# Scan stage: 63 block rows of the causal mask in the decay product, and a mask product of 256 columns

**Trace summary.** The page is one execution under the profiler, slowest core; times in us unless marked ns, Lnnn a source line. Parts: engine busy times, 40 slices in busy tenths (PEclk is TensorE's granted clock), DMA queues, the critical chain, the costliest instruction groups (busy, mean ns, idle before and its releaser), DMA issues. The chain is left out here.

```text
span 695.6 us, 13808 instructions; the slowest of 8 cores (687.4 to 695.6 us)
## 1 busy us (share of the span) xinstructions
PE 612.1 (88%) x3959; PEld 527.8 (76%) x3959; DVE 545.0 (78%) x1566; ACT 461.1 (66%) x944; POOL 396.9 (57%) x553
## 2 busy tenths in 40 slices
PE   3569999999976789999999999999997979987885
PEld 3358899989875678888888888888885657875663
DVE  4347988795876578999999999999987667624995
ACT  1089778878835678888888888888873223305761
POOL 3522644642241267798888888888897543312542
PEclk9989999999986699999999999999999999998996
DMA  7630000000000000000000000000000000000001
GB/s 193 164 102 1 1 1 1 2 1 2 1 1 13 16 10 11 11 11 11 11 12 11 11 11 11 10 4 10 11 9 2 1 0 1 1 0 1 1 1 30
DMA packets 21290, 12.24 MB, mean 18 GB/s; under 512 B 5048, under 2 KB 19360, under 8 KB 21216
## 3 DMA queue, kind: packets, MB, share of 16 engines
q1 hardware_dynamic: 19584, 11.10, 6.3%
q10 hardware_dynamic: 1632, 0.27, 0.2%
HBM read 8.47 MB, written 0.79 MB: 13 GB/s over the span
## 5 line engine op out<-in xcount | busy, mean ns | idle before, releaser
L1248 DVE SCALAR_TENSOR_TENSOR mb_conv<-mb_b_proj,conv_w,mb_conv 128x511 f32<-128x511 f32 (+1 forms) x141 | 104.2, 743 | 7.2 <-ACT mb_conv L1039 4.6
L583 PE MATMUL gat_b_o<-gat_wh,gat_probs_t 128*128 128x128 f32 x512 | 72.1, 285 | 4.8 <-ACT gat_probs_t L671 4.2
L1200 POOL TENSOR_TENSOR mb_y_gated<-mb_y,mb_z 128x256 f32<-128x256 f32 x64 | 53.3, 833 | 34.6 <-DVE mb_y L1303 34.6
L928 PEld LDWEIGHTS mb_b_y<-mb_xdt,mb_seg_exp 128*128 128x128 f32 x512 | 67.9, 193 | 3.4
L583 PEld LDWEIGHTS gat_b_o<-gat_wh,gat_probs_t 128*128 128x128 f32 x512 | 65.4, 200 | 6.2 <-ACT gat_probs_t L671 6.1
L928 PE MATMUL mb_b_y<-mb_xdt,mb_seg_exp 128*128 128x64 f32 x512 | 64.6, 269 | 0.0
L1260 DVE TENSOR_TENSOR mb_seg_exp<-mb_seg_exp,mb_xh 128x512 f32<-128x512 f32 x64 | 55.9, 873 | 5.9 <-ACT mb_seg_exp L1072 5.9
L1179 POOL TENSOR_TENSOR mb_xdt<-mb_xh,dt 128x256 f32<-128x256 f32 x64 | 41.1, 642 | 24.6 <-ACT mb_xh L1084 17.3
L1183 POOL TENSOR_TENSOR mb_xd<-mb_xh,d_wide 128x256 f32<-128x256 f32 x64 | 52.0, 813 | 0.0
L1072 ACT ACTIVATE mb_seg_exp<-mb_b_seg 128x512 f32<-128x512 f32 x64 | 38.3, 599 | 18.6 <-PE mb_b_seg L893 17.8
L656 ACT ACTIVATE gat_leaky<-gat_masked,gat_wh 128x512 f32<-128x512 f32 x64 | 45.5, 716 | 2.1
(11 more groups left out here) (340 smaller groups left out, 2000.7 us busy)
## 6 DMA issues: line engine op xcount, KB each, us to landing
X<-in_x SPq DMA_DIRECT2D x16, 256.0 KB, 7.1
mb_ct<-mb_xbc SPq DMA_DIRECT2D x16, 128.0 KB, 2.2
seg_rows_in<-cum_rows SPq DMA_DIRECT2D x128, 2.0 KB
adj<-in_adj SPq DMA_DIRECT2D x4, 256.0 KB, 4.7
w<-in_L_ffn_W SPq DMA_DIRECT2D x2, 512.0 KB
seg_rows_in<-cum_rows SPq DMA_DIRECT2D x64, 4.0 KB
w<-in_L_ffn_Wo SPq DMA_DIRECT2D x1, 512.0 KB
out<-ex_out SPq DMA_DIRECT2D x2, 256.0 KB, 2.3
```

The source lines that it names most:

```text
L583: mm = pe.matmul(b_o[u][:, t * P:(t + 1) * P], PT[t % 2][:, s, :], WH[b % RING][:, s, 0:128], start=(s == 0), stop=(s == T - 1))
L928: mm = pe.matmul(bank[:, HD * h:HD * h + HD], ES[q % 4][:, h, :], XDT[q % 2][:, HD * h:HD * h + HD], start=True, stop=True)
L1200: pool.tensor_tensor(YG[q % 2][:, 0:INNER], Y[q % 2][:, :], ZS[b % 2][:, c, :], ALU.mult).then_inc(S("y_ready"), 1)
L1248: op = dve.scalar_tensor_tensor(out=dst, in0=bank_of(b, k)[:, 0:N - back], scalar=m.CW[:, g, 3 - back:4 - back], in1=dst, op0=ALU.mult, op ...
```

**Timings so far.**

| what | value |
|---|---|
| time, median of 3 runs | 697.03 us (696.74 to 698.45) |
| the profiled execution's own time | 697.41 us |
| its span on the profiled core | 695.6 us |
| busy over the span: PE, DVE, ACT, POOL | 612.1, 545.0, 461.1, 396.9 us |
| first decay product to last (L892) | 236.4 to 518.8 us |
| exponential of a block, ACT L1072, mean | 599 ns |
| product of the decay rows L892, median | 476 ns |
| product of the mask L893, median | 395 ns |

**Task.**

```python
def segsum(a):
    T = a.shape[-1]
    cs = jnp.cumsum(a, axis=-1)
    ss = cs[..., :, None] - cs[..., None, :]
    mask = jnp.tril(jnp.ones((T, T), dtype=bool))
    return jnp.where(mask, ss, -jnp.inf)
...
A_cum = jnp.cumsum(dA, axis=-1)
Lmat = jnp.exp(segsum(dA))
xdt = xh * dtc[..., None]
Y_diag = jnp.einsum('bcln,bcsn,bhcls,bcshp->bclhp', Cc, Bc, Lmat, xdt)
```

**Modification.** The causal mask is cut into blocks: for each size 64, 32, ..., 2, each aligned pair of neighbouring runs of that size gives one block, in which the sources of the second run come after the targets of the first. A block is the product of a row of ones over its sources and a row of -1e30 over its targets, and there are 1 + 2 + ... + 32 = 63 such rows. They are loaded once, with the other late loads, into rows 10 to 31 of the first three strips of `seg_rows_in` (six DMAs of 22 rows, 88 KB each), for all four blocks of a batch. The decay product, 128 x 128 by 128 x 512 as before, thereby makes them too. What is left are the pairs of an even target and the odd source right after it. For these the second product stays, on the even targets alone: 256 columns instead of 512, written to four runs of 64 columns of the bank. To that end the bank holds, for each head, the even targets first: the decay product reads its right side with a step of two elements, and ScalarE's exponential reads the bank in order and writes with a step of two, so that `mb_seg_exp` is laid out as before.

```diff
--- before.py
+++ after.py
@@ -28,6 +28,7 @@
 G = B * OWN // P
 LN_EPS = 1e-5
 NEG = -1e30
+MASK_ROWS = 22
 LEAK = 0.2
 HEADS, HD, STATE, INNER, TAPS = 4, 64, 64, 256, 4
 STEPS = 8
@@ -151,6 +152,9 @@
         for rows in m.SEGIN:
             later.append((rows[32 * c:32 * c + 2, c * P:(c + 1) * P], IN["seg_left"]))
             later.append((rows[32 * c + 2:32 * c + 2 + 2 * HEADS, T * P:], IN["seg_right"]))
+    for rows in m.SEGIN:
+        for c in range(3):
+            later.append((rows[32 * c + 10:32 * c + 10 + MASK_ROWS, :], IN["seg_mask"][c]))
     for dst, src in later:
         sp.dma_start(dst, src).then_inc(m.later_loaded, 16)
     sp.wait_ge(m.later_loaded, 16 * len(later))
@@ -217,7 +221,7 @@
 
                 pool.wait_ge(S("masks"), 3)
                 pool.tensor_copy(m.IDENTR[:, :], m.IDENT[:, :])
-                pool.tensor_scalar(m.BELOWR[:, :], m.GT[:, :], NEG, None, ALU.mult)
+                pool.tensor_scalar(m.BELOWR[:, :], m.GT[:, :].rearrange("p (l e) -> p l e", e=2)[:, :, 0], NEG, None, ALU.mult)
 
                 for g in range(GROUPS):
                     at = slice(g * EACH * T, (g + 1) * EACH * T)
@@ -786,6 +790,9 @@
 
             return ap[first:P, q, :].unsqueeze(2).broadcast_to([P - first, HEADS, width])
 
+        def even_first(ap):
+            return ap.rearrange("p (h l e) -> p h e l", h=HEADS, e=2)
+
         def place(q):
             return q // T, q % T
 
@@ -889,8 +896,9 @@
                     if q == 0:
                         pe.wait_ge(S("z_ready"), 1)
                     wait(pe, S("seg_exp"), q)
-                    pe.matmul(b_seg[:, :], SEG[b % 2][:, c * P:(c + 1) * P], SEG[b % 2][:, T * P:], start=True, stop=False)
-                    pe.matmul(b_seg[:, :], m.IDENTR[:, :], m.BELOWR[:, :].unsqueeze(1).broadcast_to([P, HEADS, P]),
+                    pe.matmul(b_seg[:, :], SEG[b % 2][:, c * P:(c + 1) * P], even_first(SEG[b % 2][:, T * P:]), start=True, stop=False)
+                    pe.matmul(b_seg[:, :].rearrange("p (h e l) -> p h e l", h=HEADS, e=2)[:, :, 0, :], m.IDENTR[:, :],
+                              m.BELOWR[:, :].unsqueeze(1).broadcast_to([P, HEADS, P // 2]),
                               start=False, stop=True).then_inc(S("seg_sums"), 1)
 
                 def turn_x(q):
@@ -1069,7 +1077,8 @@
                         return
                     act.wait_ge(S("seg_sums"), q + 1)
                     wait(act, S("outputs"), q - 3)
-                    act.activation(ES[q % 4][:, :, :], b_seg[:, :].rearrange("p (h l) -> p h l", h=HEADS), ACT.Exp)\
+                    act.activation(ES[q % 4][:, :, :].rearrange("p h (l e) -> p h e l", e=2),
+                                   b_seg[:, :].rearrange("p (h e l) -> p h e l", h=HEADS, e=2), ACT.Exp)\
                        .then_inc(S("seg_exp"), 1)
 
                 def keep_x(q):
@@ -2128,7 +2137,7 @@
             m.CD = sb("chunk_decay", P, Q, HEADS)
             m.SEGIN = [sb(f"seg_rows_in{u}", P, T * P + HEADS * P) for u in range(2)]
             m.IDENTR = sb("ident_r", P, P, dt=F32R)
-            m.BELOWR = sb("below_r", P, P, dt=F32R)
+            m.BELOWR = sb("below_r", P, P // 2, dt=F32R)
             m.cum_rows = nc.dram_tensor("cum_rows", (2, Q, HEADS, P), F32, kind="Internal").ap()
             with ExitStack() as to_attention:
                 sb = Memory(nc, to_attention).sb
@@ -2170,8 +2179,18 @@
 
     IN["seg_left"] = nc.dram_tensor("in_seg_left", (2, P), F32, kind="ExternalInput").ap()
     IN["seg_right"] = nc.dram_tensor("in_seg_right", (2 * HEADS, HEADS * P), F32, kind="ExternalInput").ap()
+    IN["seg_mask"] = nc.dram_tensor("in_seg_mask", (3, MASK_ROWS, T * P + HEADS * P), F32, kind="ExternalInput").ap()
     out = nc.dram_tensor("out", (B * OWN, D), F32, kind="ExternalOutput").ap()
     build(nc, IN, out)
+    blocks = np.zeros((3 * MASK_ROWS, T + HEADS, P), np.float32)
+    row, size = 0, P // 2
+    while size > 1:
+        for at in range(0, P, 2 * size):
+            blocks[row, :T, at + size:at + 2 * size] = 1.0
+            blocks[row, T:, at:at + size] = NEG
+            row += 1
+        size //= 2
+    arrays["in_seg_mask"] = blocks.reshape(3, MASK_ROWS, (T + HEADS) * P)
     own = np.eye(N, dtype=np.float32)
     arrays["in_seg_left"] = np.ones((2, P), np.float32)
     arrays["in_seg_right"] = np.tile(np.repeat(-np.eye(HEADS, dtype=np.float32), P, axis=1), (2, 1))
```

**Estimate beforehand.** The prediction took TensorE to bound the steady scan, VectorE a close second. Of at most 7.0 us saved (0.11 us per block, 64 blocks), 4 us would come through: 697.0 - 4.0 = 693.0 us, range 690.0 to 697.5 us.

**Outcome.** The edit cost 0.53% of the run time.

| | before | after |
|---|---|---|
| median time | 698.45 us | 701.81 us |
| ratio, with its 95% interval | | 1.0053 (1.0035 to 1.0071) |
| ScalarE's exponential of a block, median | 598 ns | 650 ns |

What follows compares the result with a forecast made beforehand.

Steps and rivals of the forecast that it cites:

- TensorE sets the pace: Steady scan, 260 to 500 us: TensorE, busy 77.12 of 80 us, determines its length; VectorE close second at 76.31.
- a little under half: Steady scan: part of TensorE's saving of at most 7.0 us becomes waits; a little over half, 4 us, comes through.
- VectorE's 6.1 us of waits for the output products: Scan: VectorE waits only 6.1 us for output products, a reason why not all 7.0 us should come through.
- The saving on the mask's product: Mask's own product, 256 columns instead of 512: 0.11 us less per block, 7.0 us at most over 64 blocks.
- its price: Decay product in each block: keeps 512 columns, and filling more of its 128 rows should cost nothing.
- the strongest way to a slower kernel: Decay product's strided read takes twice as long: adds 0.23, saves 0.11 us per block; about 704.7 us; slower given 0.12.
- The loads: Larger loads of the mask rows: they land long before the scan; no cost was put into the sum.

**Why the prediction was wrong.**

**Main cause.** The prediction expected 4 us less, and the kernel took 2.7 to 3.4 us more. The change left the pace of the steady scan alone, since VectorE sets it, and made the scan longer by some 0.5 us on the cores that end last (282.9 against 282.4 us). After such a delay, TensorE spends more of the ODE and expert stages at the half clock (1.2 of 2.4 GHz) on these cores: the granted clock from 520 to 660 us is 0.90 instead of 0.94, and the two stages take 149.7 and 151.0 us in two traces of after, against 148.2 to 148.3 us in three traces of the kernel before, one of them with the new loads. From the first decay product to the end of the program these cores take 461.6 and 461.2 us against 459.2 us in all three. The kernel ends with its slowest core, so these 2.0 to 2.4 us are most of what it lost. Other cores show the same: of those that, like these, begin the scan with some 6 us at the half clock, all 11 in those three traces take 456.1 to 459.2 us for this stretch, and six of the seven in the two traces of after 461.2 to 461.7 us. A single addition of 0.84 us on VectorE, put into the kernel before without any part of the change, cost 2.5 us (ratio 1.0036, 1.0019 to 1.0053) and brought the same low clock, 0.89; the two such cores of its trace take 461.3 us. So a short delay is enough for such a loss, without the changed accesses; that nothing else adds to it in the changed kernel is not shown.

**"TensorE sets the pace": this is the step that failed.** The prediction let TensorE's time per block decide the length of the steady scan, and rested this on busy shares, 77.12 of 80 us for TensorE and 76.31 for VectorE. With 0.43, 0.55, 0.65 and 0.77 us of TensorE per block (rows laid out in order, before, after, the new layout alone), blocks 16 to 56 took 185.4, 184.95, 185.15 and 184.94 us. TensorE's waits moved instead: its wait for VectorE's states between 260 and 500 us was 7.2, 5.8, 4.2 and 1.1 us in the same order. An addition of 0.84 us on VectorE lengthened the same blocks by 0.8 us, nearly its whole duration. The prediction did see that part of the saving would become such waits, and took a little under half; it was all of it. It also read VectorE's 6.1 us of waits for the output products as room that it had; they stayed at 5.9 to 6.1 us in all four kernels, so that a faster TensorE did not shorten them. Beside them the list of VectorE's waits in the kernel before has only one more line in these 240 us (us in total, times, longest):

```profile
...
DVE X L1309 <- PE mb_b_yt L948: 0.9, 1, 0.9
...
```

Only the first 16 blocks followed TensorE, with 66.6, 66.9, 67.1 and 69.0 us, where VectorE still waited for exponentials (5.9 us from 236 to 262 us in the kernel before).

**The saving on the mask's product** was sized at 0.11 us per block, and that is right where the rest is left alone: with the decay rows laid out in order for TensorE, the mask's product took 0.12 us instead of 0.23. It was worth nothing to the kernel there either: 700.0 us, ratio 1.0032 (1.0013 to 1.0051).

**The decay product did not keep its price.** The prediction named its strided read and put it into the sum at nothing, without a row that showed such a read. Read every second element, its 512 columns took 0.44 us at the full clock behind a projection's product (`mb_b_proj`), and 0.50 behind the products of 128 columns that turn or project the output (`mb_b_yt`), against 0.23 and 0.31 in order. It had this read as the strongest way to a slower kernel and priced it nearly right: 0.23 us more, against 0.19 to 0.21 measured. The net was then +0.10 us per block instead of -0.11. What that would do to the time, +7.7 us, was wrong for the same reason as the gain: TensorE does not pace the steady scan. The Trainium skill (Advanced Engine Details and Errata, SBUF Cachelines) asks for two hits in a line of 16 bytes for full performance, which a step of two floats gives; these runs disagree, with 0.44 against 0.23 us, and the measurement decides.

**The loads** cost nothing, as assumed: the kernel before with them alone took 697.95 us, ratio 0.9997 (0.9980 to 1.0013).

**What stays open.** Where the 0.5 us of the scan come from was not taken apart. Some 0.25 us fall into the first 16 blocks and 0.1 us into the last seven. The 0.2 us in the 40 between them (185.15 against 184.95 us) are no more than the spread over the cores of one trace of the kernel before, 184.94 to 185.11 us. All kernels in which ScalarE writes its exponential every second element (some 650 ns per block instead of 598) have 0.1 us more in the last seven blocks, so that this write is a suspect, but no kernel had it alone. Nor was it shown at which delays the later stages lose. A delay of 0.8 us without the change was run, one of 0.5 us was not. Why the same stages spend more or less time at the half clock after it was not shown. With the layout alone the scan took 2.2 us longer, the later stages took 146.2 us at a clock of 0.94, and the kernel lost only 1.6 us (ratio 1.0023, 1.0007 to 1.0038); 1.7 us more on VectorE in the changed kernel cost 0.2 us (701.15 after 700.96 us). So the price of a delay here isn't its length, but it can't be foretold from these runs.

**What to carry to other kernels.**

Where two engines are both busy for over 95% of a stretch, the shares don't tell which one sets the pace. Nor did the waits of one trace: here each engine waited some 6 us in 240 for the other. What told them apart was a change of one engine's work with the other's kept, and one added instruction on the suspected engine. It also shows what a small delay does to the stages behind. Here an addition of 0.84 us cost 2.5 us of 698.

A layout that makes one operand of a product come in another order cost TensorE less where the data was copied anyway, once per batch, than in the product that reads it in each block: 0.43 us per block against 0.65. In this kernel it bought no time, since TensorE had the time to spare.

**What the runs showed of the hardware.**

The decay product with a step of two takes nearly the same time at both clocks, 0.45 and 0.44 us. Timeline of TensorE at the half clock, in order (the kernel before, start us, us, instruction):

```profile
...
238.72 0.63 PE L892 MATMUL mb_b_seg<-mb_seg_rows 128*128 128x512 f32 x1
239.15 0.63 PE L893 MATMUL mb_b_seg<-below_r,ident_r 128*128 128x512 f32 x1
...
```

and with a step of two (the kernel after):

```profile
...
240.35 0.64 PE L899 MATMUL mb_b_seg<-mb_seg_rows 128*128 128x512 f32 x1
240.80 0.40 PE L900 MATMUL mb_b_seg<-below_r,ident_r 128*128 128x256 f32 x1
...
```

At 1.2 GHz the 512 columns take 0.43 us in order and 0.45 us with the step; at 2.4 GHz 0.23 and 0.44 us. So the full clock gave this strided read nothing, and almost halved the read in order.

ScalarE's exponential of 512 columns, read in order and written every second element, takes 650 ns instead of 598 (duration ns min, median, max, for the mask's product and the exponential of after):

```profile
...
L900 PE MATMUL mb_b_seg<-below_r,ident_r x64: 297/316/397, 238.9 to 521.7; 128*128 128x256 f32 x64
L1080 ACT ACTIVATE mb_seg_exp<-mb_b_seg x64: 612/650/672, 239.3 to 522.1; 128x512 f32<-128x512 f32 x64
...
```

The mask's product of 256 columns took 0.15 us to its successor where it followed the strided read, and 0.12 us where it followed a read in order.

With a delay of less than one microsecond in one stage, TensorE ran longer at the half clock in stages some 100 us behind it, on the cores that ended last: 17 us of 140 before, and 31 us (2 x 0.11 x 140) with one addition on VectorE.
